# Graph layer on one core: block 0 in four column parts, g moved ahead of its rest, block 1's upper row sums on ScalarE

### Which function is being tuned?

```python
def _layernorm(x, axis=-1, eps=1e-05): ...
def adjacent_mat(adj):
    adj = adj + jnp.eye(adj.shape[0], dtype=adj.dtype)
    deg = jnp.sum(adj, axis=1)
    dinv = jnp.where(deg > 0, deg ** (-0.5), 0.0).astype(adj.dtype)
    return dinv[:, None] * adj * dinv[None, :]

h = jnp.maximum(_layernorm(x, axis=-1), 0.0)
a = adjacent_mat((adj + adj.T) * 0.5)
x = x + (adj @ a) @ h
```

### What was edited?

Block 0 is loaded in four column parts, the upper 330 columns first, then 512, 320 and 192 of the lower ones; VectorE sums them in that order. In block 0 the head of `g` is made ahead of the first piece of the row's rest. In block 1 the sums of the upper columns are taken by two ScalarE activations with an accumulator, and VectorE's addition of these columns is put off until after step 2's rest; the rest of block 1's `g` is made right behind block 1's row rest. One of the matmuls of no use is left out.

```diff
-    WARM = (14, 4, 3, 2)
+    WARM = (14, 4, 3, 1)
-    FIRST_CUTS = ((0, 5 * P), (5 * P, LOC), (LOC, N))
+    FIRST_CUTS = ((LOC, N), (0, 4 * P), (4 * P, 13 * P // 2), (13 * P // 2, LOC))
 ...
+                if b == AROWS + 1:
+                    sp.wait_ge(second_hi_added, 1)
 ...
             def head_first_row():
-                act.wait_ge(first_summed, 1)
-                c1 = FIRST_CUTS[0][1]
+                act.wait_ge(first_summed, 2)
+                c1 = FIRST_CUTS[1][1]
                 nc.scalar.copy(ring[:, 0, 0, 0:c1], S[:, 0, 0:c1]).then_inc(first_head, 1)
-                act.wait_ge(row_summed, 1)
+                act.wait_ge(row_summed, 2)
                 nc.scalar.copy(ring[:, 0, 0, c1:LOC], S[:, 0, c1:LOC]).then_inc(heads, 1)
+
+            def sum_second_hi():
+                act.wait_ge(load_second_hi, 32)
+                for j, rows in enumerate((S, AT)):
+                    nc.scalar.activation(unused_row[:, j, :], rows[:, 1, LOC:N], ACT.Copy,
+                                         accum_out=second_hi_sums[:, j:j + 1]).then_inc(second_hi_summed, 1)
 ...
             x_centre(1)
+            sum_second_hi()
             head_row(1)
 ...
+                for j, (c0, c1) in enumerate(FIRST_CUTS):
                     dve.wait_ge(load_first[j], 16)
+                    if c0 == 0:
+                        dve.wait_ge(eye_ready, 1)
+                        nc.vector.tensor_tensor(S[:, 0, 0:P], S[:, 0, 0:P], eye2[:, :],
+                                                ALU.add).then_inc(first_diag_added, 1)
+                        dve.wait_ge(first_diag_added, 1)
                     dve.wait_ge(load_first_turned[j], 16)
+                    out = S_hi[:, 0, :] if c0 == LOC else S[:, 0, c0:c1]
+                    sums = row_sum[:, 0, 1:2] if c1 == LOC else first_sums[:, j:j + 1]
+                    nc.vector.scalar_tensor_tensor(out=out, in0=S[:, 0, c0:c1], scalar=1.0, in1=AT[:, 0, c0:c1],
+                                                   op0=ALU.mult, op1=ALU.add, accum_out=sums
+                                                   ).then_inc(first_summed if j < 2 else row_summed, 1)
+                    if j == 1:
+                        dve.wait_ge(first_summed, 2)
+                        nc.vector.tensor_tensor(first_two[:, :], first_sums[:, 0:1], first_sums[:, 1:2],
+                                                ALU.add).then_inc(first_two_added, 1)
+                dve.wait_ge(first_two_added, 1)
                 dve.wait_ge(row_summed, 1)
-                nc.vector.tensor_tensor(row_sum[:, 0, 0:1], first_sums[:, 0:1], first_sums[:, 1:2],
+                nc.vector.tensor_tensor(row_sum[:, 0, 0:1], first_two[:, :], first_sums[:, 2:3],
                                         ALU.add).then_inc(first_partial_sum, 1)
 ...
                 if b == 1:
-                    dve.wait_ge(load_second_hi, 32)
+                    dve.wait_ge(second_hi_summed, 2)
+                    nc.vector.tensor_tensor(row_sum[:, 1, 1:2], second_hi_sums[:, 0:1], second_hi_sums[:, 1:2],
+                                            ALU.add).then_inc(row_summed, 1)
+                    return
 ...
+            def add_second_hi():
+                dve.wait_ge(load_second_hi, 32)
+                nc.vector.tensor_tensor(S_hi[:, 1, :], S[:, 1, LOC:N], AT[:, 1, LOC:N],
+                                        ALU.add).then_inc(second_hi_added, 1)
 ...
             first_g_factor()
+            head_of_first_g()
             dve.wait_ge(first_head, 1)
             rest_first_row(0, REST_EARLY, first_rest)
-            head_of_first_g()
             scales(0)
 ...
-                if n > 1:
+                if n > 2:
                     rest_g(n - 1)
                 scales(n)
                 if n == 1:
                     right_of_second_g()
                 rest_row(n)
+                if n == 1:
+                    rest_g(1)
+                if n == 2:
+                    add_second_hi()
```

More of the change, by code:

```diff
@@ L131, in graph_layer @@
         first_factor = sb("first_factor", [P, 1], f32)
-        first_sums = sb("first_sums", [P, 2], f32)
+        first_sums = sb("first_sums", [P, 3], f32)
+        first_two = sb("first_two", [P, 1], f32)
+        second_hi_sums = sb("second_hi_sums", [P, 2], f32)
+        unused_row = sb("unused_row", [P, 2, HIC], f32)
         bank = [ctx.enter_context(nc.psum_tensor(f"bank{b}", [P, D], f32)) for b in range(8)]
@@ L157, in graph_layer @@
         row_summed = sem("row_summed")
+        first_two_added = sem("first_two_added")
+        second_hi_summed = sem("second_hi_summed")
+        second_hi_added = sem("second_hi_added")
         degree_ready = sem("degree_ready")
@@ L495, in _ @@
             act.wait_ge(row_summed, 2 * NB + 2)
+            act.wait_ge(second_hi_added, 1)
             head_column(C_SECOND)
@@ L556, in add_first_rows @@
             def add_first_rows():
[L557 to L562, removed]
-                    dve.wait_ge(load_first[j], 16)
-                    dve.wait_ge(load_first_turned[j], 16)
-                    nc.vector.scalar_tensor_tensor(out=S[:, 0, c0:c1], in0=S[:, 0, c0:c1], scalar=1.0,
-                                                   in1=AT[:, 0, c0:c1], op0=ALU.mult, op1=ALU.add,
-                                                   accum_out=first_sums[:, j:j + 1]).then_inc(signal, 1)
@@ L568, in add_first_rows @@
-                dve.wait_ge(first_summed, 1)
+                for j, (c0, c1) in enumerate(FIRST_CUTS):
+                    dve.wait_ge(load_first[j], 16)
+                    if c0 == 0:
[3 more added lines that the diff above has]
+                        dve.wait_ge(first_diag_added, 1)
+                    dve.wait_ge(load_first_turned[j], 16)
+                    out = S_hi[:, 0, :] if c0 == LOC else S[:, 0, c0:c1]
[7 more added lines that the diff above has]
+                                                ALU.add).then_inc(first_two_added, 1)
@@ L792, in _ @@
             tail_g(Y)
+            dve.wait_ge(second_hi_added, 1)
             rest_column(C_SECOND)
```

### What did one profiled run look like?

One profiled execution on the slowest core, in us unless ns is written; L12 is line 12 of the kernel. 1 busy time (PEld: TensorE's weight loads), 2 busy tenths in 40 slices (PEclk: granted clock), 3 DMA queues, 4 the chain that ended last, 5 costly groups with the idle time before them and its releaser, 6 DMA issues.

```text
span 164.9 us, 2195 instructions
## 1 busy us (share of the span) xinstructions
PE 159.6 (97%) x729; PEld 133.9 (81%) x729; DVE 130.1 (79%) x259; ACT 93.6 (57%) x169; POOL 31.3 (19%) x57
## 2 busy tenths in 40 slices
PE   6899999999999999999999999999999999999992
PEld 5568888888888888888888999998888888888881
DVE  1497889888888897799987857989999898976302
ACT  3865889888888946996050634446335566353000
POOL 5252554457455560000000000000000000000000
DMA  4999999999996000000001790004000030003303
GB/s 162 381 410 409 401 414 410 410 410 409 401 320 174 1 0 0 0 0 2 4 0 37 236 424 16 0 0 164 0 0 6 0 127 0 0 0 127 133 0 127
DMA packets 8313, 25.22 MB, mean 153 GB/s; under 512 B 899, under 2 KB 2179, under 8 KB 8301
## 3 DMA queue, kind: packets, MB, share of 16 engines
q1 hardware_dynamic: 7869, 24.38, 39.0%
q10 hardware_dynamic: 432, 0.69, 1.2%
HBM read 22.14 MB, written 2.77 MB: 151 GB/s over the span
## 4 chain that ended last, share of the span: by engine, by line
PE 93%; DMA 3%; DVE 1%; SPq 0%; issue 0%; DVEq 0%
PE bank L892 49%; PE bank L937 40%; DMA AT<-in_adj_t_dram 3%; PE bank L946 2%; PE bank L983 1%; PE bank L944 1%; DVE x_res L750 0%; DVE S L565 0%; SPq L261 0%; SPq L251 0%; DVEq L564 0%
## 5 line engine op out<-in xcount | busy, mean ns | idle before, releaser
L892 PE MATMUL bank<-g,ring 128*128 128x512 f32 (+1 forms) x352 | 80.2, 390 | 0.0
L892 PEld LDWEIGHTS bank<-g,ring 128*128 128x128 f32 (+1 forms) x352 | 66.0, 188 | 14.2 <-issue 0.4
L427 ACT CAST ring<-AT 128x512 fp32r<-128x512 f32 (+1 forms) x49 | 27.9, 588 | 29.4 <-PE bank L937 24.8
L937 PE MATMUL bank<-ring,z 128*128 128x330 f32 (+1 forms) x210 | 39.5, 347 | 0.0
L937 PEld LDWEIGHTS bank<-ring,z 128*128 128x128 f32 x210 | 35.3, 189 | 3.6
L684 DVE TENSOR_TENSOR ring<-AT,ring 128x512 fp32r<-128x512 f32 (+1 forms) x45 | 27.7, 644 | 3.2 <-ACT ring L427 3.0
L750 DVE TENSOR_TENSOR x_res<-x_res,bank 128x512 f32<-128x512 f32 (+1 forms) x18 | 11.1, 643 | 9.7 <-PE bank L937 9.6
L334 POOL TENSOR_TENSOR power<-base,neg_half 128x2 f32<-128x2 f32 (+1 forms) x11 | 13.8, 1259 | 9.7 <-DVE base L596 9.7
L937 PE MATMUL bank<-ring,t_even 128*128 128x512 f32 x60 | 14.1, 390 | 0.0
L937 PE MATMUL bank<-ring,t_odd 128*128 128x512 f32 x60 | 14.0, 390 | 0.0
L582 DVE SCALAR_TENSOR_TENSOR S<-S,AT 128x1024 f32<-128x1024 f32 (+1 forms) x11 | 13.4, 1215 | 0.1
(11 more groups left out here) (80 smaller groups left out, 134.4 us busy)
## 6 DMA issues: line engine op xcount, KB each, us to landing
S<-in_adj_dram SPq DMA_DIRECT2D x9, 677.0 KB, 8.3
AT<-in_adj_t_dram SPq DMA_DIRECT2D x9, 677.0 KB, 9.5
x_in<-in_x_dram SPq DMA_DIRECT2D x11, 256.0 KB, 6.6
x_res<-in_x_t_dram SPq DMA_DIRECT2D x1, 2708.0 KB, 9.3
out_t_dram<-x_res SPq DMA_DIRECT2D x8, 256.0 KB, 2.1
out_t_dram<-x_res SPq DMA_DIRECT2D x4, 165.0 KB, 2.0
S<-in_adj_dram SPq DMA_DIRECT2D x1, 512.0 KB, 6.3
AT<-in_adj_t_dram SPq DMA_DIRECT2D x1, 512.0 KB, 7.1
```

Source lines behind the costliest of these rows:

```text
L427: nc.scalar.copy(piece(q)[:, 0, 0:cols.stop - cols.start], AT[:, k, cols]).then_inc(heads, 1)
L892: return nc.tensor.matmul(dst, stationary, rhs[0:r, parts[1], :], start=first, stop=final)
L937: last = nc.tensor.matmul(dst[:, cols], stationary(parts[0]), moving[:, parts[1], cols], start=first and parts == (0, 0), stop=final and p ...
```

### How fast was the old version?

| | |
|---|---|
| time, median of 3 runs | 166.62 us (166.59 to 166.63) |
| profiled execution: time / span | 166.65 us / 164.9 us |
| PE busy | 159.6 us, 97% |
| DVE busy | 130.1 us, 79% |
| ACT busy | 93.6 us, 57% |
| POOL busy | 31.3 us, 19% |
| granted TensorE clock, mean | 1.00 of full speed |
| chain that ended last | PE 93%, DMA 3%, DVE 1% |

### Did it help?

Run time stayed within half a per cent, up by 0.27%.

The changed kernel takes 166.86 us (median of 22 runs, 166.46 to 168.25) where the kernel before takes 166.52 (22 runs, 166.24 to 166.91). The ratio is 1.0027, with a 95% interval of 1.0014 to 1.004: slower by 0.34 us by the medians. The runs spread over more than the difference, so a single trace has to be read with its own time. The first trace of the changed kernel is of an execution of 166.50 us, one of its shortest; a second one, taken with the first experiments, is of 166.85 us and so stands for the median. That of before is of 166.65, 0.13 above its median. One run among the experiments (169.5 us, at a granted clock of 0.987) counts as slow and is left out of the ratio there; without it the median of that kernel would be 166.72 us and not 166.77.

What follows compares the result with a forecast made beforehand. TensorE, running without pause from its first real matmul, was taken to bound the kernel. Degree some 0.1 us earlier plus about 0.06 from g first start TensorE some 0.15 us earlier: 166.47 us, between 166.15 and 166.80.

Steps and rivals of the forecast that it cites:

- 0.1 and 0.15 us: Block 0: the degree comes some 0.1 us earlier, at 8.6 to 8.65, and TensorE starts some 0.15 us earlier.
- TensorE would wait for nothing at steps 1 and 2: After the first matmul: the slack for blocks 1 and 2 shrinks to about 0.2 us but holds, so the gain stays.
- The step that failed: From 10.42 us TensorE never pauses, so time moves only by the first real matmul's start, less any later gap.
- The way to a slower time that the prediction named: Steps 1 and 2: VectorE's added work makes g late by 0.3 us or more in each, giving 167.0 us.
- 0.06 us for this order: Block 0: making g ahead of the rest saves about 0.06 of the 1.69 us from degree to first matmul.
- the half microsecond: Block 0: moving the rest behind g delays block 1's sums by some 0.5 us against the first matmul.
- slack at block 1: Step 1: block 1's g was there at 15.54 and the step begins at 15.9, a slack of 0.4 us.
- 0.3 us given back: Block 1: taking 0.49 us of upper sums off VectorE gives 0.3 us back against the delay of its sums.

Runs made afterwards that it cites:

- the first experiments: The changed kernel run again unaltered for a second trace, 166.77 us, ratio 1.0021; beside it, its block 0 changes alone and its block 1 changes alone.
- That half alone: Only block 1's changes (upper sums on ScalarE, addition put off, rest of g moved up) made to the kernel before: 166.54 us, ratio 1.0004.

### Why was the prediction wrong?

**What held.** The degree of block 0 comes somewhat earlier with the four parts, and the first real matmul too; the forecast was 0.1 and 0.15 us, and the traces show 0.28 and about 0.3 in an execution near the median, 0.61 and 0.61 in one of the shortest. As the trace of before is itself of an execution 0.13 us above its median, the typical gain is smaller, by estimate under 0.2 us: the chain described below is 0.51 us longer, and the medians differ by 0.34. That TensorE would wait for nothing at steps 1 and 2 also held in both traces of the changed kernel; with block 1 left as before and the rest of the change in place it waited 0.23 us at step 1.

**The step that failed.** The prediction took it that the time moves only by the start of the first real matmul, since TensorE runs without a pause from there, and it looked for later gaps at the next two blocks alone; so it came to 166.47 us where 166.86 were measured. A TensorE without a pause has room only as far as its suppliers have. In the kernel before, VectorE's last rest of `g` ended at 64.66 us and TensorE's tail step, which needs it, began at 64.77, where by its own pace of 0.2264 us a weight load it was due at 64.72: the two were level, with VectorE the later by 0.05 us. So every tenth that TensorE gained turned into a wait, at step 6 and at the tail step. With TensorE alone started some 0.4 us later in the changed kernel, the time stayed at 166.77 us. In all eight traces, the tail step began 0.11 or 0.12 us behind the end of that last rest, and the time was the start of the tail step plus 101.82 to 101.88 us. The way to a slower time that the prediction named (VectorE's added work makes `g` late, 167.0 us) had the right engine, but looked for the wait at steps 1 and 2.

**The main cause.** The time is set by VectorE's chain from block 0's degree, block by block, to the tail's rest of `g`, and the change makes that chain longer by 0.51 us while the degree comes only 0.28 us earlier in the execution near the median. The time rose with it, by 0.20 us between these two traces and by 0.34 between the medians. 0.35 of the 0.51 come from `g` ahead of the rest: before, the rest of 384 columns ran while GpSimd raised the degree to its power, and now VectorE idles there for 0.40 us and does the rest behind it. Nothing was gained in return: the forecast counted 0.06 us for this order, but `g` needs that power too, and from the degree to the first real matmul it is 1.69 us in both kernels (8.73 to 10.42 before, 8.12 to 9.81 changed). With this reordering alone in the kernel before (and one useless matmul less; three more of them did not move the changed kernel's time) the time rose from 166.53 to 166.78 us, a ratio of 1.0014 (1.0005 to 1.0023). The forecast had the half microsecond, but as a delay against the earlier matmul, to be paid out of a slack at block 1, and not as VectorE time lost for good.

**The smaller term.** The other 0.16 us lie in blocks 1 and 2, where the forecast counted 0.3 us given back. ScalarE's sums do shorten block 1 on VectorE, by 0.35 us, but the addition is still to be done, 0.4 us behind step 2, and the rest of block 1's `g` left another of GpSimd's power waits: there it had made the wait longer by 0.55 us, where it stands now it takes 0.66. That half alone measured 166.54 us, a ratio of 1.0004 that cannot be told from 1. With the put-off addition moved on to where VectorE idles near 62 us, the changed kernel came to a ratio of 1.0002 (0.9992 to 1.0011).

**The slack at block 1** was put at 0.4 us from a rate of 0.23 us a matmul. At 0.2264 a step takes 5.43 us, and it was 0.3. This did not decide the outcome.

The Trainium skill's page "Perfetto Trace Analysis", section "Identifying the Most-Contended Engine", says to work first on the engine with the highest occupancy, with TensorE judged by its weight loads. Over the whole span the trace differs: VectorE, at 79% against 81% of weight loads, set the end. Within the first stage it agrees: from 20 to 60 us of the kernel before VectorE was busy 87% of the time and the weight loads 83%.

What stays open is what the four column parts bring by themselves. The landing that VectorE waits for moved by 0.7 us between the traces of kernels with the same load (the sum of the 512 columns began between 6.33 and 7.07 us), more than the effect in question. Ten of the 22 runs of the changed kernel took over 167.0 us and none of the 22 of before, and no execution of that length was traced, so part of the 0.34 us may be theirs. A late landing could make them: in the trace where that sum began at 7.07 (of the kernel with the put-off addition moved) the degree came at 8.77, and with the changed kernel's chain behind it (56.4 us from the degree to the end of the last rest of `g`) the time would be 167.2 us, by estimate. Why the four parts should land late more often is not shown.

### What carries over to other kernels?

A consumer that never pauses does not show that it alone sets the time: before counting on an earlier start, compare the moment at which its supplier finishes the last thing with the moment at which it is used, at the last step of the stage and not at the first. On a serial supplier, look at what fills its waits on other engines. An operation inside such a wait costs nothing as long as the wait does not grow by it, and the same operation moved behind the wait makes everything later on that engine later: here a rest of 0.55 us cost some 0.35 us up to the end of the stage. Moving another operation ahead of it gains nothing if that one waits for the same thing.

### What did the runs show of the hardware?

GpSimd's power of 128x2 values took 0.71 us in block 1 and 1.26 us in the later blocks of the kernel before, where VectorE makes a rest of `g` at the same time (from 18.51 us beside the power from 18.55); in the changed kernel, with that rest moved away, it took 0.71 in block 2 as well. GpSimd's lines, three of the kernel before (blocks 0, 1 and 2) and block 2 of the changed one:

```profile
9.03 0.57 POOL L324 TENSOR_TENSOR power<-base,neg_half 128x1 f32<-128x1 f32 x1 [1.50 <-DVE base L596]
...
13.97 0.71 POOL L334 TENSOR_TENSOR power<-base,neg_half 128x2 f32<-128x2 f32 x1 [1.92 <-DVE base L596]
...
18.55 1.26 POOL L334 TENSOR_TENSOR power<-base,neg_half 128x2 f32<-128x2 f32 x1 [0.78 <-DVE base L596]
...
18.59 0.71 POOL L342 TENSOR_TENSOR power<-base,neg_half 128x2 f32<-128x2 f32 x1 [0.78 <-DVE base L621]
```

Most of what is gained by filling that wait with VectorE work is thus paid back by the wait growing by 0.55 us. Not every such overlap costs this: in block 0 of the kernel before, the power (of 128x1) had run for 0.22 us when VectorE began the rest of 384 columns, and it took 0.57 us, against 0.56 in the changed kernel with VectorE idle. What makes the difference was not tested. The Trainium skill's "GPSIMD Engine Reference", section "Specifications", has GpSimd's access to the on-chip memory shared with VectorE, with contention where a VectorE instruction reads two inputs from there. The rest of `g` reads two, and its 0.55 us agree; the rest in block 0 reads two as well, and its trace shows no such cost.

TensorE's granted clock showed 1.00 of full speed over the whole first stage of the changed kernel, and the waits of 0.2 to 0.5 us ahead of two of its steps cost no more than their own length: behind the wait at step 6 the weight loads came every 0.226 us, as ahead of it.
